# Attention with relations: row maxima turned twelve rows at a time, each head's three picked by ones in the stack of k

## The chip, the cores and the metric

The kernel runs on one core of one Trainium2 chip. The metric is the device time of one execution in microseconds (us). TensorE is the matrix engine (PE in the profile, its loads of the stationary operand PEld), VectorE is DVE, ScalarE is ACT, GpSimd is POOL, and SyncE (SP) issues most transfers.

## The reference

Sixteen graphs of 512 nodes with 128 features go through two layers. The change touches only the attention of the first:

```python
q = (src @ Wq + bq).reshape(Bb, Nn, h, dh).transpose(0, 2, 1, 3)    # 16 x 8 heads x 512 x 16
k = (src @ Wk + bk).reshape(Bb, Nn, h, dh).transpose(0, 2, 1, 3)
scores = jnp.einsum('bhid,bhjd->bhij', q, k) / np.sqrt(dh)
attn = jax.nn.softmax(scores, axis=-1)
for r in range(Wv.shape[0]):
    v_r = (src @ Wv[r] + bv[r]).reshape(Bb, Nn, h, dh).transpose(0, 2, 1, 3)
    out = out + jnp.einsum('bhij,bhjd->bhid', attn * (adj_matrix == r)[:, None], v_r)
attn_out = out.transpose(0, 2, 1, 3).reshape(Bb, Nn, Dm) @ Wo + bo
```

Behind it come a layer norm, a feed-forward part with gelu and a layer norm, and then a second encoder: two rounds of graph attention, a layer norm, a feed-forward part with relu, a layer norm.

## The kernel before

The program has two stages. `attention` works through all 16 batches and leaves its results in DRAM; `encoders` does the rest. `attention` is written a second time for adjacency values beyond 0 and 1, behind a flag; with these inputs that copy (`general=True`) doesn't run.

**Scores in parts.** q and k are split into three bf16 parts each. Six products of parts are summed by stacking them on the partitions: `q_stack` and `k_stack` hold 6 x 16 = 96 rows (`KROWS`) for each of 8 heads and 512 nodes. There are two of each stack, for even and odd batches. The parts go out to DRAM and come back as stacks by twelve transfers a batch (`load_stacks`, `load_rows`, on SP; at the start six of them on ScalarE's queue).

**Row maxima.** Softmax needs the largest score of each row of queries. `natural` computes the scores with the queries on the partitions, from the 96 rows, two chunks of 128 queries at a time into the two banks of `nat_ps`; VectorE reduces each over its 512 columns into `row_max` (`take_nat`). When the four heads of a group g have all their chunks, `split_max` on VectorE makes the negated maxima into three bf16 parts in four small steps, `max_part` [128, chunk, head, 3]. `turn_max` on TensorE then turns them onto the partitions, one transpose for each head and chunk, 16 in all, with the three columns of a head as the stationary operand and the identity as the moving one. They land in partitions 96 to 98 of `nat_ps`, heads 0 and 1 of the group in one bank, heads 2 and 3 in the other. ScalarE copies the first two (`take_max` L425) and VectorE the other two (`take_max` L582) into rows 96 to 98 (`MROWS` = 3) of the same heads in `q_stack`. Rows 96 to 98 of `k_stack` are ones, written once by VectorE at the start (L538). `scores` multiplies 99 rows (`STACK`) and so gets score minus row maximum, with the keys on the partitions, into `st_ps`; ScalarE takes the exponential (`exp_pair`, L453).

**Units.** A batch is cut into 8 units u: group g = u // 4, key chunk u % 4. In a unit, VectorE masks heads 0 and 1 (`mask_unit`, L592) and GpSimd heads 2 and 3 (`mask_pair`, L342) of the probabilities with the adjacency; TensorE gathers with the values, once with the plain probabilities (denominators and relation 0) and once with the masked ones (`gather`, L827). The order on each engine is written out by hand and tied by semaphores:

- The second group (g = 1) of batch b is turned in unit 3 of batch b, and the first group (g = 0) of batch b + 1 in unit 7 of batch b. For batch 0 the first group is turned ahead of all units.
- On TensorE a turn stands behind the plain gather of the unit before and ahead of its masked gather. The next `natural` (L796) waits for both copies of the maxima, since it overwrites the bank; `scores` of the new group waits for them as well.
- On VectorE the copy L582 comes first in units 3 and 7, then what is left of the reading of projections (`take_v`, L552; in unit 3 only), then the mask L592, then the reductions L561.
- On ScalarE the copy L425 stands between the two exponentials of unit 2 and of unit 6. In unit 6 the second part of q and k of batch b + 2 (`take_rest`, L407) is ahead of it. GpSimd's `split_rest` (L333, 1024 elements on 128 partitions, two inputs) waits for L407 and makes the third part. There is no L407 and no L333 for b + 2 in the last two batches.
- The start: ScalarE issues three loads of weights, loads its table and waits for x turned (`take_x`, L396). Then come q and k (`take_qk`, L403), their splitting, the store of the parts, the loads of the stacks, and the first `natural`. VectorE starts with the two memsets of L538 and then prepares the values' weights. GpSimd starts with the two identities (`make_identities`, L1008 and L1010) and then fills `v_stat` (L307, L308).

Of the kernel before, what the change touches and what calls it, by code (L numbers as in the profile page):

```python
# [5 lines left out]
F32 = mybir.dt.float32  # L6
BF16 = mybir.dt.bfloat16
I32 = mybir.dt.int32
ALU = mybir.AluOpType
ACT = mybir.ActivationFunctionType  # L10
AX_X = mybir.AxisListType.X

P = 128
HEADS = 8
DH = 16
N = 512
D = 128
CH = N // P
HG = 2
HPG = HEADS // HG  # L20
# [3 lines left out]
PARTS = [(0, 0), (1, 0), (2, 0), (0, 1), (1, 1), (0, 2)]  # L24
KROWS = len(PARTS) * DH
MROWS = 3
STACK = KROWS + MROWS
SCALE = float(DH) ** -0.5
NEG = -9000000000000000.0

# [23 lines left out]
def attention(nc, B, x, adj, weights, attn_dram, neg_dram, part_dram, consts, ahead, flag, general):  # L54
# [22 lines left out]
    ident_f, ident_b = consts["ident_f"], consts["ident_b"]  # L77

    with phase(nc) as (ctx, sems):
        def sb(name, shape, dt):  # L80
            return ctx.enter_context(nc.sbuf_tensor(f"{name}_{tag}", shape, dt))

        def sem(name):
            return sems.new(f"{name}_{tag}")
# [14 lines left out]
        qk_rest = sb("qk_rest", [P, 2, N], F32)  # L99
        q_stack = [sb(f"q_stack{p}", [STACK, HEADS, N], BF16) for p in range(2)]  # L100
        k_stack = [sb(f"k_stack{p}", [STACK, HEADS, N], BF16) for p in range(2)]
        v_stat = [sb(f"v_stat{p}", [P, CH, T, HEADS, 32], F32) for p in range(2)]
# [3 lines left out]
        max_part = sb("max_part", [P, CH, HPG, MROWS], BF16)  # L106
# [15 lines left out]
        def bank(name):  # L122
            return ctx.enter_context(nc.psum_tensor(f"{name}_{tag}", [P, 512], F32))

        st_ps = ctx.enter_context(nc.psum_tensor(f"st_ps_{tag}", [P, 4, 512], F32))
        nat_ps = ctx.enter_context(nc.psum_tensor(f"nat_ps_{tag}", [P, 2, 512], F32))
        out_ps = bank("out_ps")
        misc = bank("misc")
        max_ps = nat_ps[KROWS:STACK, :, :].rearrange("p a n -> p (a n)").bitcast(BF16).rearrange("p (h n) -> p h n", h=HPG)
        miscb = misc[:].bitcast(BF16)  # L130

        zeroed, made = sem("zeroed"), sem("made")
        first_rest, first_part1 = sem("first_rest"), sem("first_part1")
        ahead_in, late_in, bias_ready = sem("ahead_in"), sem("late_in"), sem("bias_ready")
        half_ready, ones_ready, other_ready, counted, flag_ready = (
# [6 lines left out]
        v_ready, stack_ones, v_fill = sem("v_ready"), sem("stack_ones"), sem("v_fill")  # L142
# [11 lines left out]
        max_turned, max_ready, max2_ready = sem("max_turned"), sem("max_ready"), sem("max2_ready")  # L154
# [146 lines left out]
        def _(pool):  # L301
            if not general:
                make_identities(nc, pool, consts, zeroed, made)
            for p in range(2):


                nc.gpsimd.memset(v_stat[p][:, :, 0, :, :], 0.0 if general else 1.0).then_inc(v_fill, 1)  # L307
                nc.gpsimd.memset(v_stat[p][:, :, 1:, :, :], 0.0).then_inc(v_fill, 1)  # L308
# [80 lines left out]
        def _(act):  # L389
            nc.scalar.dma_start(wv[:], Wv[0:NV].rearrange("r p n -> p r n")).then_inc(wv_in, 16)  # L390
            nc.scalar.dma_start(bv_rows[:], bv[0:NV].partition_broadcast(P)).then_inc(wv_in, 16)
            nc.scalar.dma_start(wo[:], Wo).then_inc(wv_in, 16)

            def take_x(n):
                act.wait_ge(x_turned, n + 1)
                nc.scalar.activation(xT[:], misc[:], ACT.Copy).then_inc(xT_ready, 1)  # L396
# [25 lines left out]
            def take_max(n, p, g):  # L422

                act.wait_ge(max_turned, n * HG + g + 1)
                nc.scalar.activation(q_stack[p][KROWS:STACK, g * HPG:g * HPG + 2, :], max_ps[:, 0:2, :],  # L425
                                     ACT.Copy).then_inc(max_ready, 1)

            def take_out(n, g):
                act.wait_ge(gathered, (n * UNITS + (g + 1) * CH) * R)
# [52 lines left out]
            def step(b, p, first=False, last=False, b2=True, b3=True):  # L482
                for u in range(UNITS):
# [24 lines left out]
                    if u == 2:  # L508
                        take_max(b, p, 1)
# [24 lines left out]

        @block.vector
        def _(dve):
            for p in range(2):
                nc.vector.memset(k_stack[p][KROWS:STACK, :, :], 1.0).then_inc(stack_ones, 1)  # L538
            if not general:
                dve.wait_ge(wv_in, 16 * 3)  # L540
                nc.vector.tensor_tensor(wv[:, 1, :], wv[:, 1, :], wv[:, 0, :], ALU.subtract).then_inc(v_ready, 1)
# [37 lines left out]
            def take_max(n, p, g):  # L579

                dve.wait_ge(max_turned, n * HG + g + 1)
                nc.vector.tensor_copy(q_stack[p][KROWS:STACK, g * HPG + 2:(g + 1) * HPG, :],  # L582
                                      max_ps[:, 2:4, :]).then_inc(max2_ready, 1)

            def mask_unit(b, p, u, pair, r, first=False):
                i = (b * UNITS + u) * R + r
# [38 lines left out]
            if not general:  # L625
# [3 lines left out]
                for t in range(2):  # L629
                    dve.wait_ge(first_part1, t + 1)  # L630
                    last = nc.vector.tensor_tensor(qk_part[:, 2, t], qk_rest[:, t], qk_part[:, 1, t], ALU.subtract)
# [101 lines left out]
        def _(pe):  # L733
# [23 lines left out]

            def turn_max(n, g):
                pe.wait_ge(max_parts, n * HG + g + 1)
                for h in range(HPG):  # L760
                    for c in range(CH):
                        last = nc.tensor.transpose(max_ps[:, h, c * P:(c + 1) * P], max_part[:, c, h, :], ident_b[:])
                last.then_inc(max_turned, 1)

            def turn_out(n, g):
# [234 lines left out]
            for c in range(CH):  # L1000
                last = nc.tensor.transpose(st_ps[:, 0, c * P:(c + 1) * P], z_first[:, c, :], ident_f[:])
# [3 lines left out]
def make_identities(nc, pool, consts, zeroed, made):  # L1005
    for k, name in enumerate(("ident_f", "ident_b")):
        m = consts[name]
        nc.gpsimd.memset(m[:], 0.0).then_inc(zeroed, 1)  # L1008
        pool.wait_ge(zeroed, k + 1)
        nc.gpsimd.affine_select(out=m[:], in_=m[:], compare_op=ALU.not_equal, fill=1.0, base=0,  # L1010
                                pattern=[[-1, P]], channel_multiplier=1).then_inc(made, 1)


def feed_forward_loads(sp, w1_sb, w2_sb, w1, w2, loaded):
# [755 lines left out]
def encoders(nc, B, x, attn_dram, F, h_dram, neg_dram, gat_weights, out, consts, ahead):  # L1770

    with phase(nc) as (ctx, sems):
        t_ff_ps, t_y_ps, t_z1_ps, t_z2_ps, h_stored, t_sync, t_gpsimd, t_scalar, t_tensor, t_vector = encoder_tail(
            nc, ctx, sems, B, x, attn_dram, F, h_dram, consts, ahead)
        g_first_loads, g_sync, g_gpsimd, g_scalar, g_tensor, g_vector = gat_encoder(
            nc, ctx, sems, B, h_dram, neg_dram, gat_weights, out, consts, (t_ff_ps, t_y_ps, t_z1_ps, t_z2_ps), h_stored)
        block = ctx.enter_context(nc.Block())

        def in_turn(tail, gat):

            next(tail)
            next(gat)
            next(tail)
            next(gat)

        @block.sync
        def _(sp):
            t_sync(sp, g_first_loads)
            g_sync(sp)

        @block.gpsimd
        def _(pool):
            next(t_gpsimd(pool))
            next(g_gpsimd(pool))

        @block.scalar
        def _(act):
            in_turn(t_scalar(act), g_scalar(act))

        @block.tensor  # L1800
        def _(pe):
            in_turn(t_tensor(pe), g_tensor(pe))

        @block.vector
        def _(dve):
            in_turn(t_vector(dve), g_vector(dve))


def program(nc, inputs, out):
    x, adj = inputs["x"], inputs["adj"]  # L1810
    B = x.shape[0]

    def layer(prefix, names):
        return [inputs[f"{prefix}_{name}"] for name in names.split()]

    attn_dram = nc.dram_tensor("attn", (B, P, CH, D), F32, kind="Internal").ap()
    neg_dram = nc.dram_tensor("neg", (B, P, CH, N), BF16, kind="Internal").ap()
    part_dram = nc.dram_tensor("part", (P, 3, 2, N), BF16, kind="Internal").ap()
    h_dram = nc.dram_tensor("h", (B, P, N), F32, kind="Internal").ap()
    attention_weights = layer("L0_gnn", "Wq bq Wk bk Wv bv Wo")  # L1820

    with ExitStack() as ctx:
        consts = {}
        for name, dt, width in (("ident_f", F32, P), ("ident_b", BF16, P), ("dist_max", F32, 1), ("neg_half", F32, CH)):
            consts[name] = ctx.enter_context(nc.sbuf_tensor(name, [P, width], dt))
        flag = ctx.enter_context(nc.sbuf_tensor("flag", [1, 1], I32))
        tail_weights = layer("L0_gnn", "bo W1 b1 W2 b2 g1 beta1 g2 beta2")
        F = tail_weights[1].shape[1]

        ahead = {"weights": tail_weights}  # L1830
        for name, shape in (("w1", [P, F]), ("w2", [P, F // P, D]), ("bo_rows", [P, D]), ("cols", [P, 5]), ("b1_col", [P, F // P]),
                            ("beta1_b2", [P, 1]), ("yT", [P, N]), ("yT_b2", [P, N]), ("z1_ahead", [P, CH, D])):
            ahead[name] = ctx.enter_context(nc.sbuf_tensor(f"t_{name}", shape, F32))
        attention(nc, B, x, adj, attention_weights, attn_dram, neg_dram, part_dram, consts, ahead, flag, general=False)
        with nc.If(nc.values_load(flag[:], min_val=0, max_val=P) != 0):
            attention(nc, B, x, adj, attention_weights, attn_dram, neg_dram, part_dram, consts, ahead, flag, general=True)
        encoders(nc, B, x, attn_dram, F, h_dram, neg_dram,
                 layer("L1_gnn", "W1 a1 W2 a2 w_ff1 b_ff1 w_ff2 b_ff2 g_ln1 b_ln1 g_ln2 b_ln2"), out, consts, ahead)
# [21 lines left out]
```

## Time and profile before

| | |
|---|---|
| runs, median (lowest to highest) | 1263.95 us (1262.98 to 1268.14), 3 runs |
| profiled execution: time, span | 1263.89 us, 1262.1 us |
| busy: PE, DVE, ACT, POOL | 1145.3, 958.7, 757.7, 614.6 us |
| turning the maxima on PE (L762) | 512 instructions, 34.2 us |
| the copies behind it (L425 ACT, L582 DVE) | 32 each, 32.5 and 22.3 us |

The span goes from the first to the last instruction; the execution's own time is 1.8 us longer. Busy time of PE counts pipelined matrix instructions by a modelled end, so a busy PE isn't PE at its peak. "Idle before" a group is the time in which its engine did nothing just ahead of it, with what ended the wait; an instruction that has been issued but cannot yet get at its data counts as busy.

### The profile page before, as it was taken

The numbers are of one execution on the slowest core, as the hardware profiler recorded it, in microseconds if no ns is written. First come the engines' busy times: TensorE is split into PE (matmuls) and PEld (weight loads), VectorE is DVE, ScalarE is ACT, GpSimd is POOL, SyncE is SP. The second block draws the span as 40 slices with busy tenths as digits, with TensorE's granted clock in tenths as the row PEclk, the third lists the DMA queues.
The fourth block names the chain that finished last, engine by engine and source line by source line (L and its number), as shares of the span: only waits on it lengthen the run. The fifth ranks groups of instructions, "written<-read, shape, count | busy, mean of one in ns | idle before, by whom it ended". The sixth has DMA issues, their size and how long they took to land. (4 is left out here: it accounts for less than half of the span.)

```text
span 1262.1 us, 23071 instructions
## 1 busy us (share of the span) xinstructions
PE 1145.3 (91%) x7052; PEld 576.0 (46%) x7052; DVE 958.7 (76%) x2181; ACT 757.7 (60%) x1130; POOL 614.6 (49%) x455
## 2 busy tenths in 40 slices
PE   4889999999999999999999886999869999999995
PEld 1323333333333333333333334777636767667664
DVE  5888888888888888888888883555568787877862
ACT  3566666667666666666766644555456665766651
POOL 3456566665565656656556423656112424233343
PEclk7799999999999999999999997999989999999998
DMA  7425534552652553455265112223222323233110
GB/s 170 94 80 114 92 101 91 108 103 71 141 91 79 112 91 101 90 108 102 73 134 92 45 43 78 84 91 120 90 83 93 106 78 100 75 100 107 60 51 25
DMA packets 88377, 115.81 MB, mean 92 GB/s; under 512 B 9856, under 2 KB 61440, under 8 KB 88320
## 3 DMA queue, kind: packets, MB, share of 16 engines
q1 hardware_dynamic: 87280, 114.40, 37.3%
q10 hardware_dynamic: 1040, 0.72, 0.3%
q8 instruction: 27, 0.44, 0.2%
q14 instruction: 30, 0.25, 0.1%
HBM read 81.54 MB, written 33.55 MB: 91 GB/s over the span
## 5 line engine op out<-in xcount | busy, mean ns | idle before, releaser
L561 DVE TENSOR_REDUCE row_max_f<-nat_ps_f 128x1 f32<-128x512 f32 x512 | 327.6, 684 | 75.9 <-PE nat_ps_f L796 74.0
L342 POOL TENSOR_TENSOR masked_f<-probs_f,maskT_f 128x1024 f32<-128x1024 f32 x123 | 261.9, 2129 | 243.8 <-DVE masked_f L592 109.6
L453 ACT ACTIVATE probs_f<-st_ps_f 128x1024 f32<-128x1024 f32 x256 | 251.3, 1023 | 83.5 <-PE st_ps_f L809 82.4
L796 PE MATMUL nat_ps_f<-k_stack_f,q_stack_f 96*128 96x512 bf16 x512 | 167.5, 392 | 40.1 <-DVE row_max_f L561 19.1
L592 DVE TENSOR_TENSOR masked_f<-probs_f,maskT_f 128x1024 f32<-128x1024 f32 x123 | 164.8, 1340 | 0.5
L827 PE MATMUL out_ps_f<-masked_f,v_stat_f 128*32 128x512 f32 x1024 | 141.6, 603 | 0.5 <-DVE masked_f L603 0.5
L796 PEld LDWEIGHTS nat_ps_f<-k_stack_f,q_stack_f 96*128 96x128 bf16 x512 | 40.3, 98 | 211.8 <-DVE row_max_f L561 144.1
L827 PE MATMUL out_ps_f<-probs_f,v_stat_f 128*32 128x512 f32 x1024 | 136.3, 604 | 0.5
L809 PE MATMUL st_ps_f<-q_stack_f,k_stack_f 99*128 99x512 bf16 x512 | 134.3, 381 | 0.3
L1533 ACT ACTIVATE g_E<-g_tm,g_neg_top 128x512 f32<-128x512 f32 x128 | 90.7, 711 | 18.1 <-DVE g_neg_top L1711 8.0
L323 POOL TENSOR_SCALAR adj_is_f<-adj_in_f 128x512 bf16<-128x512 int32 x64 | 95.6, 1495 | 4.8 <-DMA adj_in_f<-in_adj 4.8
L1701 DVE SCALAR_TENSOR_TENSOR g_tm<-t_ff_ps,g_col,g_a 128x512 f32<-128x512 f32 x128 | 86.8, 742 | 12.1 <-ACT g_col L1520 7.6
L1707 DVE CUSTOM_DVE_ANT_0 g_tm<-g_tm,g_neg 128x512 f32<-128x512 f32 x128 | 80.6, 687 | 0.0
L809 PEld LDWEIGHTS st_ps_f<-q_stack_f,k_stack_f 99*128 99x128 bf16 x512 | 47.6, 98 | 60.9 <-issue 13.4
L1619 PE MATMUL t_z_ps<-g_E,g_whs 128*128 128x512 f32 x128 | 62.3, 633 | 9.8 <-POOL g_whs L1466 9.8
L1253 PE MATMUL t_ff_ps<-t_yT,t_w 128*128 128x512 f32 x128 | 59.9, 612 | 10.1 <-issue 9.1
L1244 PE MATMUL t_y_ps<-t_w,t_gT 128*128 128x128 f32 x512 | 65.0, 275 | 0.0
L1664 PE MATMUL t_y_ps<-g_w_ff,g_rT 128*128 128x128 f32 x512 | 65.0, 275 | 0.0
L1631 PE MATMUL t_z_ps<-g_whs,g_E 128*128 128x128 f32 x512 | 65.0, 275 | 0.0
L1631 PEld LDWEIGHTS t_z_ps<-g_whs,g_E 128*128 128x128 f32 x512 | 62.2, 192 | 4.3 <-issue 4.3
L1664 PEld LDWEIGHTS t_y_ps<-g_w_ff,g_rT 128*128 128x128 f32 x512 | 62.6, 193 | 0.0
L1244 PEld LDWEIGHTS t_y_ps<-t_w,t_gT 128*128 128x128 f32 x512 | 62.2, 192 | 0.3 <-issue 0.3
(167 smaller groups left out, 1835.2 us busy)
## 6 DMA issues: line engine op xcount, KB each, us to landing
adj_in_f<-in_adj SPq DMA_DIRECT2D x16, 1024.0 KB, 5.3
g_neg<-neg SPq DMA_DIRECT2D x32, 512.0 KB, 3.4
part<-qk_part_f SPq DMA_DIRECT2D x16, 768.0 KB, 3.3
q_stack_f<-part SPq DMA_DIRECT2D x90, 128.0 KB, 4.5
k_stack_f<-part SPq DMA_DIRECT2D x90, 128.0 KB, 7.3
neg<-neg_out_f SPq DMA_DIRECT2D x16, 512.0 KB, 8.6
x_in_f<-in_x SPq DMA_DIRECT2D x16, 256.0 KB, 2.8
attn<-attn_sb_f SPq DMA_DIRECT2D x16, 256.0 KB, 2.0
```

What stands on the lines that cost most here:

```text
L323: nc.gpsimd.tensor_scalar(adj_is[:, rows], adj_in[:, rows], value, None, op).then_inc(adj_cast, 1)
L342: nc.gpsimd.tensor_tensor(masked[:, u % 2, 2:4, :], probs[:, u % 2, 2:4, :], maskT[p][:, 0, u % CH, :].rearrange("p (a n) -> p a n", a=1). ...
L453: nc.scalar.activation(probs[:, u % 2, 2 * pair:2 * pair + 2, :], st_ps[:, 2 * pair:2 * pair + 2, :], ACT.Exp, scale=SCALE).then_inc(exp_d ...
L561: nc.vector.tensor_reduce(row_max[:, g, k // 2, c:c + 1], nat_ps[:, j, :], AX_X, ALU.max).then_inc(nat_used, 1)
L592: nc.vector.tensor_tensor(masked[:, slot, 2 * pair:2 * pair + 2, :], probs[:, u % 2, 2 * pair:2 * pair + 2, :], maskT[p][:, r, u % CH, :]. ...
L796: nc.tensor.matmul(nat_ps[:, j, :], q_stack[p][0:KROWS, h, c * P:(c + 1) * P], k_stack[p][0:KROWS, h, :], start=True, stop=True).then_inc( ...
L809: last = nc.tensor.matmul(st_ps[:, 2 * pair + i, :], k_stack[p][0:STACK, h, jc * P:(jc + 1) * P], q_stack[p][0:STACK, h, :], start=True, s ...
L827: done = nc.tensor.matmul(out_ps[32 * i:32 * i + 32, :], v_stat[p][:, jc, t, g * HPG + i, :], src[:, i, :], start=(jc == 0 and t == 0), st ...
L1244: last = nc.tensor.matmul(y_ps[p][:, c, :], gT[p][:, f, c * P:(c + 1) * P], w2_sb[:, f, :], start=False, stop=(f == FC - 1))
L1533: nc.scalar.activation(E[l][:, c, :], tm[l][:, c, :], ACT.Exp, bias=neg_top[l][:, c:c + 1], accum_out=sums[l][:, c:c + 1]).then_inc(exp_do ...
L1631: last = nc.tensor.matmul(o_ps[:, i, :], E[1][:, c, i * P:(i + 1) * P], whs[1][:, c, :], start=False, stop=(c == CH - 1))
L1664: last = nc.tensor.matmul(y_ps[:, i, :], rT[:, f, i * P:(i + 1) * P], w_ff2_sb[:, f, :], start=False, stop=(f == FC - 1))
```

## The change

The four heads' parts of the maxima are turned together, 12 columns in one transpose for each chunk, and the same is done again for the second bank: 8 transposes in place of 16. The 12 turned rows land in partitions 96 to 107. ScalarE copies all 12 rows of the first bank into rows 96 to 107 of `q_stack` for two heads, reading them twice; VectorE does the same from the second bank for the other two. So each head of `q_stack` has the maxima of all four heads of its group. `k_stack` has ones in a head's own three of these rows and zeros in the nine others, so that `scores`, now over 108 rows, adds only its own. The pattern is built by GpSimd at the start in a constant `own` [128, 8] (`make_own_rows`), and copied over 512 columns into `k_stack` by VectorE (first stack) and ScalarE (second stack), in place of the two memsets.

```diff
-STACK = KROWS + MROWS
+STACK = KROWS + HPG * MROWS
...
-        max_ps = nat_ps[KROWS:STACK, :, :].rearrange("p a n -> p (a n)").bitcast(BF16).rearrange("p (h n) -> p h n", h=HPG)
+        max_ps = nat_ps[KROWS:STACK, :, 0:N // 2].bitcast(BF16)
...
+        own_rows = consts["own"][KROWS:STACK, :].rearrange("p (h a) -> p h a", a=1).broadcast_to([STACK - KROWS, HEADS, N])
...
                 make_identities(nc, pool, consts, zeroed, made)
+                make_own_rows(nc, pool, consts["own"], own_made)
...
             nc.scalar.dma_start(wo[:], Wo).then_inc(wv_in, 16)
+            if not general:
+                act.wait_ge(own_made, 3)
+            nc.scalar.activation(k_stack[1][KROWS:STACK, :, :], own_rows, ACT.Copy).then_inc(stack_ones, 1)
...
-                nc.scalar.activation(q_stack[p][KROWS:STACK, g * HPG:g * HPG + 2, :], max_ps[:, 0:2, :],
-                                     ACT.Copy).then_inc(max_ready, 1)
+                nc.scalar.activation(q_stack[p][KROWS:STACK, g * HPG:g * HPG + 2, :],
+                                     max_ps[:, 0:1, :].broadcast_to([HPG * MROWS, 2, N]), ACT.Copy).then_inc(max_ready, 1)
...
-            for p in range(2):
-                nc.vector.memset(k_stack[p][KROWS:STACK, :, :], 1.0).then_inc(stack_ones, 1)
+            if not general:
+                dve.wait_ge(own_made, 3)
+            nc.vector.tensor_copy(k_stack[0][KROWS:STACK, :, :], own_rows).then_inc(stack_ones, 1)
...
                 nc.vector.tensor_copy(q_stack[p][KROWS:STACK, g * HPG + 2:(g + 1) * HPG, :],
-                                      max_ps[:, 2:4, :]).then_inc(max2_ready, 1)
+                                      max_ps[:, 1:2, :].broadcast_to([HPG * MROWS, 2, N])).then_inc(max2_ready, 1)
...
-                for h in range(HPG):
+                for half in range(2):
                     for c in range(CH):
-                        last = nc.tensor.transpose(max_ps[:, h, c * P:(c + 1) * P], max_part[:, c, h, :], ident_b[:])
+                        last = nc.tensor.transpose(max_ps[:, half, c * P:(c + 1) * P], max_part[:, c].rearrange("p h s -> p (h s)"),
+                                                   ident_b[:])
...
+def make_own_rows(nc, pool, own, own_made):
+
+    view = own[:].rearrange("p (g h) -> p g h", g=HG)
+    nc.gpsimd.memset(own[:], 1.0).then_inc(own_made, 1)
+    pool.wait_ge(own_made, 1)
+    nc.gpsimd.affine_select(out=view, in_=view, compare_op=ALU.is_ge, fill=0.0, base=-KROWS,
+                            pattern=[[0, HG], [-MROWS, HPG]], channel_multiplier=1).then_inc(own_made, 1)
+    pool.wait_ge(own_made, 2)
+    nc.gpsimd.affine_select(out=view, in_=view, compare_op=ALU.is_ge, fill=0.0, base=KROWS + MROWS - 1,
+                            pattern=[[0, HG], [MROWS, HPG]], channel_multiplier=-1).then_inc(own_made, 1)
```

## Rows read from the trace of the kernel before

**Rows 1.** Two stretches: length, busy PE, PEld, DVE, ACT, POOL; clock, DMA share.
```profile
46.00:400.00 354.00, 330.13 (x2140) 118.02 (x2139) 298.11 (x463) 228.01 (x265) 213.37 (x111) 1.00 0.47 100
...
766.00:1262.00 496.00, 456.08 (x2630) 327.44 (x2630) 329.65 (x1194) 285.00 (x582) 185.11 (x218) 0.97 0.27 85
```

**Rows 2.** Groups by line: busy us, mean ns of one, idle before and releasers.
```profile
L796 PE MATMUL nat_ps_f<-k_stack_f,q_stack_f 96*128 96x512 bf16 x512 | 167.5, 392 | 40.1 <-DVE row_max_f L561 19.1 <-ACT q_stack_f L425 11.3 <-DMA q_stack_f<-part 7.1
...
L809 PE MATMUL st_ps_f<-q_stack_f,k_stack_f 99*128 99x512 bf16 x512 | 134.3, 381 | 0.3
...
L762 PE MATMUL nat_ps_f<-ident_b,max_part_f 128*3 128x128 bf16 x512 | 34.2, 221 | 15.8 <-DVE max_part_f L576 15.7
```

**Rows 3.** Timeline, second-group turn of batch 6: start us, length us, what, idle before.
```profile
334.30 0.89 PE L762 MATMUL nat_ps_f<-ident_b,max_part_f 128*3 128x128 bf16 x13 [0.29 <-DVE max_part_f L576]
...
335.40 1.02 ACT L425 ACTIVATE q_stack_f<-nat_ps_f 3x1024 bf16<-3x1024 bf16 x1 [2.22 <-PE nat_ps_f L762]
335.40 0.70 DVE L582 COPY q_stack_f<-nat_ps_f 3x1024 bf16<-3x1024 bf16 x1 [1.15 <-PE nat_ps_f L762]
...
336.46 1.22 DVE L592 TENSOR_TENSOR masked_f<-probs_f,maskT_f 128x1024 f32<-128x1024 f32 x1
...
336.61 0.60 PE L796 MATMUL nat_ps_f<-k_stack_f,q_stack_f 96*128 96x512 bf16 x2 [0.40 <-ACT q_stack_f L425]
...
337.60 1.28 DVE L561 TENSOR_REDUCE row_max_f<-nat_ps_f 128x1 f32<-128x512 f32 x2
```

**Rows 4.** Timeline, first-group turn in unit 7 of batch 5.
```profile
312.57 2.14 POOL L333 TENSOR_TENSOR qk_part_f<-qk_rest_f,qk_part_f 128x1024 bf16<-128x1024 f32 x1 [1.22 <-ACT qk_part_f L407]
...
313.18 0.70 DVE L582 COPY q_stack_f<-nat_ps_f 3x1024 bf16<-3x1024 bf16 x1 [1.15 <-PE nat_ps_f L762]
313.91 1.87 DVE L592 TENSOR_TENSOR masked_f<-probs_f,maskT_f 128x1024 f32<-128x1024 f32 x1
...
315.82 2.49 DVE L561 TENSOR_REDUCE row_max_f<-nat_ps_f 128x1 f32<-128x512 f32 x4
...
316.56 0.39 PE L796 MATMUL nat_ps_f<-k_stack_f,q_stack_f 96*128 96x512 bf16 x1 [0.66 <-DVE row_max_f L561]
```

**Rows 5.** Timeline of VectorE, masks behind the first and last of 14 such turns.
```profile
88.78 1.78 DVE L592 TENSOR_TENSOR masked_f<-probs_f,maskT_f 128x1024 f32<-128x1024 f32 x1
...
674.30 1.78 DVE L592 TENSOR_TENSOR masked_f<-probs_f,maskT_f 128x1024 f32<-128x1024 f32 x1
```

**Rows 6.** Timeline, TensorE's loads behind the second-group turn of batch 0.
```profile
67.03 0.11 PEld L796 LDWEIGHTS nat_ps_f<-k_stack_f,q_stack_f 96*128 96x128 bf16 x2 [2.16 <-DMA k_stack_f<-part]
```

**Rows 7.** Timeline of VectorE, mask behind the turn in unit 7 of batch 14.
```profile
717.32 1.23 DVE L592 TENSOR_TENSOR masked_f<-probs_f,maskT_f 128x1024 f32<-128x1024 f32 x1
```

**Rows 8.** Timeline of the start and of the very first turn.
```profile
1.18 0.29 POOL L1010 TENSOR_SCALAR_AFFINE_SELECT ident_f<-ident_f 128x128 f32<-128x128 f32 x1 [0.25 <-POOL ident_f L1008]
...
1.77 0.29 POOL L1010 TENSOR_SCALAR_AFFINE_SELECT ident_b<-ident_b 128x128 bf16<-128x128 bf16 x1
...
2.31 1.28 ACT L396 ACT_TABLE_LOAD   x1 [2.31 <-issue]
...
5.85 0.60 ACT L396 ACTIVATE xT_f<-misc_f 128x512 f32<-128x512 f32 x1 [2.26 <-PE misc_f L738]
...
5.92 3.47 DVE L538 MEMSET k_stack_f<- 3x4096 bf16 x1 [0.80 <-issue]
...
6.59 2.04 PE L743 MATMUL misc_f<-xT_f,wq_f 128*128 128x512 f32 x2 [0.78 <-DMA bk_col_f<-in_L_gnn_bk]
...
20.25 1.91 ACT L446 ACTIVATE adj_dist_f<-adj_in_f 128x2048 bf16<-128x2048 int32 x1 [7.21 <-issue]
...
25.70 1.03 PE L796 MATMUL nat_ps_f<-k_stack_f,q_stack_f 96*128 96x512 bf16 x2 [7.15 <-DMA q_stack_f<-part]
...
42.88 1.02 ACT L425 ACTIVATE q_stack_f<-nat_ps_f 3x1024 bf16<-3x1024 bf16 x1 [0.31 <-PE nat_ps_f L762]
```

More of the change, by code:

```diff
@@ L128, in attention @@
         misc = bank("misc")
-        max_ps = nat_ps[KROWS:STACK, :, :].rearrange("p a n -> p (a n)").bitcast(BF16).rearrange("p (h n) -> p h n", h=HPG)
+        max_ps = nat_ps[KROWS:STACK, :, 0:N // 2].bitcast(BF16)
         miscb = misc[:].bitcast(BF16)
-        zeroed, made = sem("zeroed"), sem("made")
+        own_rows = consts["own"][KROWS:STACK, :].rearrange("p (h a) -> p h a", a=1).broadcast_to([STACK - KROWS, HEADS, N])
+        zeroed, made, own_made = sem("zeroed"), sem("made"), sem("own_made")
         first_rest, first_part1 = sem("first_rest"), sem("first_part1")
@@ L1823, in program @@
         consts = {}
-        for name, dt, width in (("ident_f", F32, P), ("ident_b", BF16, P), ("dist_max", F32, 1), ("neg_half", F32, CH)):
+        for name, dt, width in (("ident_f", F32, P), ("ident_b", BF16, P), ("dist_max", F32, 1), ("neg_half", F32, CH),
+                                ("own", F32, HEADS)):
             consts[name] = ctx.enter_context(nc.sbuf_tensor(name, [P, width], dt))
```

## Prediction

> **What bounds the kernel now.** I read the stretches first, then the groups by line, and then the timeline around each place that the change touches. In the attention stage, from 46 to 400 us, TensorE is busy 330.13 of 354 us at full clock and VectorE 298.11, and in the encoder stage, from 766 us on, TensorE leads again with 456.08 of 496 [rows 1]. The encoder stage has none of the changed instructions, so I count nothing there. In attention the reader should not see one busy engine but a relay. TensorE turns the maxima 32 times, as 512 matrix instructions of 221 ns each that overlap [rows 2]. Around each turn both TensorE and VectorE stand still, so it lies on the path at first sight. Whether shortening it pays depends on what comes next, and the two kinds of turn differ.
>
> *Second-group turn* (heads 4 to 7, unit 3 of a batch). At 334.30 TensorE has waited 0.29 us for the last VectorE step. VectorE has then waited 1.15 us when its copy starts at 335.40, ScalarE starts its copy at the same time, the next mask follows on VectorE at 336.46 for a plain 1.22 us, and TensorE's next `natural` waits 0.40 us for ScalarE's copy [rows 3]. Nothing here waits for a third party.
>
> *First-group turn* (heads 0 to 3 of the next batch, unit 7). VectorE's copy starts at 313.18 and its mask at 313.91, but the mask takes 1.87 us, not 1.22. GpSimd runs L333 from 312.57 for 2.14 us, to 314.71; the mask ends at 315.78, 1.07 after that. The reduction starts at 315.82, and TensorE waits 0.66 us for it at 316.56 [rows 4]. So the mask did its work only when GpSimd was done, and 0.8 us of standing still (314.71 less 313.91) are hidden in its busy time. L333 was released by ScalarE's L407, which stands ahead of the turn in ScalarE's order, so it doesn't move with the turn. All 14 such turns from 88.78 to 674.30 look so, with masks of 1.78 to 1.88 us [rows 5].
>
> **The change, part by part.**
>
> *Turning.* 16 transposes become 8, with 12 stationary columns in place of 3 and the same 128 moving columns. Thirteen of them take 0.89 us and one takes 0.22 [rows 2, 3], so the step is (0.89 - 0.22)/12 = 0.056 us. The eight left out are worth 8 x 0.056 = 0.45 us per turn. The wider load of weights could lengthen the step. The loads of 96 and 99 rows by 128 columns allow matrix instructions of 392 and 381 ns with 512 columns, and tell nothing against it [rows 2]; the bound is no gain at one end, 0.45 at the other, and I take 0.45, since 128 moving columns stay.
>
> *Where it pays.* Sixteen second-group turns. In 15 of them all waiters move by 0.45: 6.75 us. In batch 0 TensorE's next `natural` waits 2.16 us of load time for a transfer of the k stack, not for ScalarE [rows 6], so nothing there. Of the 16 first-group turns, 14 are followed by the mask behind L333: it would start at 313.46 in place of 313.91 and end at 315.78 as before, and reductions, GpSimd's next mask and TensorE's `natural` hang on it. Nothing there: 14 x 0.45 = 6.3 us are lost. The turn at the end of batch 14 has no L333 beside it (its mask takes 1.23) [rows 7]: 0.45. The very first turn leaves ScalarE idle for only 0.31 us, as its copies of q and k end just before [rows 8]: 0.3. Sum 6.75 + 0.45 + 0.3 = 7.5 us.
>
> By the Trainium skill (SBUF — State Buffer, Who interferes with whom), VectorE with two SBUF inputs and GpSimd share a port pair that is an exclusive lock for the whole instruction, and the other one stands still. The trace agrees: 1.07 us of mask are left when L333 ends. By that rule the 14 turns give nothing, as summed here; if the pair merely shared its rate, they would give 14 x 0.45 more.
>
> *The copies behind the turn.* ScalarE reads one half of the turned rows twice and writes 12 partitions; the length stays at 1024 elements, so 1.02 us stays [rows 3]. VectorE's copy is also 1024 elements, 0.70 now [rows 3]. The trace shows no copy that reads its row twice. Lower bound 0.70; upper bound the 1.22 us of a mask with as many elements [rows 3]. I take 0.70, as types, memory and inner row are the same.
>
> By the Trainium skill (Vector Engine (DVE) Microarchitecture Reference, section 5.1 on performance modes) the packed mode asks for two-byte operands with an inner step of one, and a row read again and again kept its mode. No row here shows that. By that rule the sum stays; at the other bound it is that of the slow rival below.
>
> *Scores.* The stack of k and q has 108 rows in place of 99. `natural` with 96 rows takes 392 ns and `scores` with 99 takes 381 [rows 2]: rows cost nothing. Zero.
>
> *The start.* Two memsets of k's rows leave VectorE, the second of which runs from 5.92 for 3.47 us. One 12 x 4096 copy comes to VectorE, one to ScalarE, and three small GpSimd instructions ahead of both. On GpSimd the identities end at 1.77 + 0.29 = 2.06. Three instructions on 8 columns, none longer than the 0.29 that a select takes on 128, with a hand-over of 0.25 ahead of each select, end by 2.06 + 3 x 0.29 + 2 x 0.25 = 3.4 (estimate). GpSimd's fills of v_stat follow and have time. VectorE's copy at the mask's rate (1.22/1024) would take 4.9 us and end at 8.3, ahead of the 9.39 at which its memsets end now: nothing. Even a few us behind GpSimd's fills would still meet a q path that is itself late, below.
>
> ScalarE has no such cover. Its table load ends at 2.31 + 1.28 = 3.59, and its first copy, of x turned, starts at 5.85 when TensorE has it; now 4096 elements go in between. Its row of 2048 elements took 1.91 us and that of 1024 took 1.02, so 4096 take 1.91 + 2048 x 0.00087 = 3.7 us: from 3.6 to 7.3. The x copy is 1.4 us late, and with it q's projection at 6.59, the split, the store of the parts, all twelve loads of a stack behind it on SP's and ScalarE's queues, and the first `natural` [rows 8]. I take 1.4; q's projection waits for a bias column until just when x is ready, so that hides at most 0.1. Lower bound 0 (at 2048 elements' 1.91 it would end at 5.5, before 5.85); upper bound 2.7, if the table load comes only after the wait for GpSimd (1.28 more).
>
> *Sum.* The profiled execution took 1263.89 us on a span of 1262.1. 1263.89 - 7.5 + 1.4 = 1257.8 us, span 1256.0. The median of the runs, 1263.95, is the same within 0.1.
>
> **The rivals.**
>
> *All turns pay.* The masks behind L333 end earlier too, since L333 or the mask itself gives way: 6.3 us more, 1251.5. For it: VectorE and TensorE both idle at these turns. Against it: 14 masks that end 1.07 after L333. Chance 0.10.
>
> *The second-group gain is taken back.* Each batch could be set by something that doesn't move, as in batch 0 by a transfer of a stack. Then only the start's 1.4 and the 0.75 of the two single turns stay: 1263.89 + 1.4 - 0.75 = 1264.5. Against it: from batch 1 on, TensorE's wait at this place is for ScalarE [rows 3]. Chance 0.12.
>
> *Slower: the doubled read halves VectorE's copy.* At 1.22 in place of 0.70 the copy costs 0.52 and the turn gives 0.45, on the very engine whose reductions follow without a gap at 337.60 [rows 3]. 16 x 0.07 = 1.1 us more, plus 1.4: 1266.4. At the first-group turns it is covered, ending 313.95 before 314.71. It decides from a copy of about 1.06 us, where 0.45 less 0.36 over 15 turns just pays the start. Chance 0.06.
>
> *Forecast.* Chance 0.68, for 1256.4 (start free) to 1259.1 (start 2.7). The rest, 0.04, for a start or a clock that behaves otherwise.
>
> **How the numbers follow.** About 0.5%, or 6.3 us, is what a measurement of this kernel can tell from no change: 1257.6. The forecast lies on that line, slightly above. Faster by more: 0.10 from the first rival and 0.42 of the forecast's 0.68, about 0.29, with a little of the rest: 0.40. Within: the forecast's other part 0.39, the second rival, the third: 0.55. Slower by over 0.5%: 0.05. The range, 1251.5 to 1263.5, takes in the first rival and all of the forecast's bounds and leaves out most of the other two.
>
> **What the changed profile would show.** 256 turning matrix instructions in place of 512; from a turn's first instruction to ScalarE's copy about 0.65 us in place of 1.10. VectorE's copy at 0.70 (1.2: third rival). At first-group turns masks of about 2.3 us, ending 1.07 after L333 (1.8: first rival). A batch lasting some 44.5 us in place of 45.0 (44.1: first rival; 45.0: second). Copy of x at about 7.3 and first `natural` at 27.1 in place of 25.70. The encoder stage keeps its length. I would be wrong above all if the cost at the start isn't carried through to the first `natural`, or if a step of 0.056 us doesn't hold for 12 stationary columns.

## The result and the profile after

The changed kernel takes 1259.27 us (median of 6 runs, 1257.72 to 1261.04) against 1265.74 of the kernel before (6 runs, 1262.98 to 1268.14). The ratio is 0.9949, with a 95% interval of 0.9932 to 0.9966: 6.5 us less. The forecast was 1257.8 against 1263.89, a ratio of 0.9952. Here and below, a ratio compares fast runs alone; an execution over 1.5% above the fastest of its kernel is left out. The profiled execution is the slowest of the six, 1261.04 us on a span of 1259.3. So the two profiles, taken at 1262.1 and 1259.3, show only 2.8 of the 6.5 us, and the first question is where the rest is.

The groups by line, as in [rows 2]: busy us, mean ns of one, idle time before them and what ended it.
```profile
L804 PE MATMUL nat_ps_f<-k_stack_f,q_stack_f 96*128 96x512 bf16 x512 | 169.4, 397 | 44.6 <-DVE row_max_f L568 23.6 <-ACT q_stack_f L431 11.3 <-DMA q_stack_f<-part 7.1
L817 PE MATMUL st_ps_f<-q_stack_f,k_stack_f 108*128 108x512 bf16 x512 | 134.9, 382 | 0.3
L769 PE MATMUL nat_ps_f<-ident_b,max_part_f 128*12 128x128 bf16 x256 | 20.0, 222 | 16.6 <-DVE max_part_f L583 16.6
```
Half the turning instructions are gone at the same 222 ns, and 108 rows cost what 99 did. But TensorE now idles 23.6 us ahead of `natural` for VectorE's reductions, where it idled 19.1 [rows 2].

The timeline of the second-group turn of batch 6 (start us, length us, what, idle before), the place of [rows 3]:
```profile
335.44 0.45 PE L769 MATMUL nat_ps_f<-ident_b,max_part_f 128*12 128x128 bf16 x5 [0.30 <-DVE max_part_f L583]
...
335.73 0.33 PE L769 MATMUL nat_ps_f<-ident_b,max_part_f 128*12 128x128 bf16 x3
...
336.09 1.02 ACT L431 ACTIVATE q_stack_f<-nat_ps_f 12x1024 bf16<-12x1024 bf16 x1 [1.78 <-PE nat_ps_f L769]
336.09 0.70 DVE L589 COPY q_stack_f<-nat_ps_f 12x1024 bf16<-12x1024 bf16 x1 [0.70 <-PE nat_ps_f L769]
...
337.17 1.22 DVE L599 TENSOR_TENSOR masked_f<-probs_f,maskT_f 128x1024 f32<-128x1024 f32 x1
...
337.31 0.60 PE L804 MATMUL nat_ps_f<-k_stack_f,q_stack_f 96*128 96x512 bf16 x2 [0.40 <-ACT q_stack_f L431]
...
338.30 1.28 DVE L568 TENSOR_REDUCE row_max_f<-nat_ps_f 128x1 f32<-128x512 f32 x2
```
From the turn's first instruction to the copies it is 0.65 us in place of 1.10, both copies keep their length, and everything behind them moves along: `natural` 1.87 us behind the turn's start in place of 2.31.

The first-group turn in unit 7 of batch 5, as in [rows 4]:
```profile
313.23 0.44 PE L769 MATMUL nat_ps_f<-ident_b,max_part_f 128*12 128x128 bf16 x5 [0.66 <-DVE max_part_f L583]
...
313.71 2.13 POOL L336 TENSOR_TENSOR qk_part_f<-qk_rest_f,qk_part_f 128x1024 bf16<-128x1024 f32 x1 [1.22 <-ACT qk_part_f L413]
...
313.88 0.70 DVE L589 COPY q_stack_f<-nat_ps_f 12x1024 bf16<-12x1024 bf16 x1 [0.70 <-PE nat_ps_f L769]
...
314.61 2.32 DVE L599 TENSOR_TENSOR masked_f<-probs_f,maskT_f 128x1024 f32<-128x1024 f32 x1
...
316.96 2.48 DVE L568 TENSOR_REDUCE row_max_f<-nat_ps_f 128x1 f32<-128x512 f32 x4
...
317.71 0.39 PE L804 MATMUL nat_ps_f<-k_stack_f,q_stack_f 96*128 96x512 bf16 x1 [1.10 <-DVE row_max_f L568]
```
The copy starts earlier against L336, the mask grows from 1.87 to 2.32 us, and it still ends 1.09 after L336 (316.93 less 315.84). The 0.44 us taken from the turn come back as TensorE's wait, 1.10 in place of 0.66. This is where the idle time of the groups by line grows.

The start, as in [rows 8]:
```profile
2.37 1.28 ACT L398 ACT_TABLE_LOAD   x1 [2.37 <-issue]
...
2.74 5.68 DVE L545 CAST k_stack_f<-own 12x4096 bf16<-12x4096 f32 x1 [2.74 <-POOL own L1030]
...
3.66 3.61 ACT L398 ACTIVATE k_stack_f<-own 12x4096 bf16<-12x4096 f32 x1
...
7.30 0.60 ACT L402 ACTIVATE xT_f<-misc_f 128x512 f32<-128x512 f32 x1
...
27.58 1.04 PE L804 MATMUL nat_ps_f<-k_stack_f,q_stack_f 96*128 96x512 bf16 x2 [7.06 <-DMA q_stack_f<-part]
```
ScalarE's copy delays that of x from 5.85 to 7.30, and the first `natural` comes 1.88 us later. VectorE's copy took longer than the forecast's 4.9. GpSimd's four fills of `v_stat` ran beside it, the last of them:
```profile
5.33 0.95 POOL L311 MEMSET v_stat_f<- 128x1024 f32 x1
```
That fill ends at 6.28 and the copy 2.14 us behind it.

To find the missing time I cut the span at the first instruction of each of the 32 turns. The first turn comes at 42.98 in place of 41.30 (+1.68), and the next one 0.53 closer behind it: the copies start 1.05 us behind the start of the very first turn in place of 1.58. Of the 15 stretches that begin at a second-group turn, 13 last 22.32 to 22.34 us in place of 22.77 to 22.79, and the other two lose 0.50 and 0.46. The 14 that begin at a pinned first-group turn keep their 22.1 to 22.4 us, except three: 23.80, 23.52 and 23.68. The last, of batch 15, loses 0.45. Gains 13 x 0.45 + 0.50 + 0.46 + 0.45 = 7.26, losses in the three 1.40 + 1.32 + 1.32 = 4.04, behind the last turn 0.75 less, the encoder stage unchanged. 1.68 - 0.53 - 7.26 + 4.04 - 0.75 = -2.8, the difference of the spans. The windows around one of the three (length, busy PE, PEld, DVE, ACT, POOL, granted clock, DMA share, GB/s):
```profile
176.50:179.50 3.00, 2.59 (x21) 0.99 (x22) 2.26 (x3) 2.52 (x3) 2.13 (x1) 1.00 0.00 0
179.50:182.90 3.40, 1.88 (x12) 0.35 (x10) 3.25 (x5) 2.88 (x3) 2.12 (x1) 0.99 0.57 231
182.90:186.30 3.40, 3.40 (x14) 0.33 (x10) 2.10 (x3) 0.00 (x0) 0.00 (x0) 0.50 0.71 123
186.30:189.70 3.40, 3.31 (x20) 1.45 (x20) 2.70 (x6) 2.33 (x3) 2.85 (x2) 1.00 1.15 130
```
In the third row TensorE's granted clock is 0.50, its level of 1.2 GHz, and it finishes 14 instructions in the whole stretch. The row above holds the wait behind a first-group turn. In batch 0 both kernels have a stretch at half clock, as every profile here has; from the second turn to the last the kernel before has none in its profile. So the profiled execution gives back 4 us in a way that the forecast left to its last 0.04, "a start or a clock that behaves otherwise". Such a stretch is called a fall below, and those counted lie behind the second turn or a later one.

The pause alone doesn't decide whether the clock falls. Here is another first-group turn of the changed kernel with no fall behind it, and then the same place in the kernel before:
```profile
316.40:319.90 3.50, 2.19 (x13) 0.46 (x12) 3.01 (x5) 2.67 (x3) 2.13 (x1) 1.00 0.55 225
```
```profile
315.20:318.70 3.50, 2.63 (x14) 0.57 (x14) 3.07 (x5) 2.93 (x4) 2.13 (x1) 1.00 0.55 225
```
Taken over the same 3.4 us behind each of the 14 pinned turns, TensorE is busy 1.9 to 2.3 us in the changed kernel, whether the clock falls behind it or not, and 2.4 to 2.6 in the kernel before.

### The profile page after: what moved, and what is told of

Read it like the earlier page. It is cut to its first block and busy times, and to the rows that moved or that the text cites. A ratio compares the mean times of both kernels' runs of the same rounds, so it can differ in the third digit from the quotient of the medians.

```text
span 1259.3 us, 22563 instructions
## 1 busy us (share of the span) xinstructions
PE 1135.8 (90%) x6796; PEld 562.2 (45%) x6796; DVE 962.7 (76%) x2180; ACT 760.9 (60%) x1131; POOL 614.3 (49%) x458
## 5 line engine op out<-in xcount | busy, mean ns | idle before, releaser
L804 PE MATMUL nat_ps_f<-k_stack_f,q_stack_f 96*128 96x512 bf16 x512 | 169.4, 397 | 44.6 <-DVE row_max_f L568 23.6
L599 DVE TENSOR_TENSOR masked_f<-probs_f,maskT_f 128x1024 f32<-128x1024 f32 x123 | 170.6, 1387 | 0.5
L817 PE MATMUL st_ps_f<-q_stack_f,k_stack_f 108*128 108x512 bf16 x512 | 134.9, 382 | 0.3
L817 PEld LDWEIGHTS st_ps_f<-q_stack_f,k_stack_f 108*128 108x128 bf16 x512 | 47.8, 98 | 61.3 <-issue 14.2
```

What stands on the lines that cost most here:

```text
L599: nc.vector.tensor_tensor(masked[:, slot, 2 * pair:2 * pair + 2, :], probs[:, u % 2, 2 * pair:2 * pair + 2, :], maskT[p][:, r, u % CH, :]. ...
L804: nc.tensor.matmul(nat_ps[:, j, :], q_stack[p][0:KROWS, h, c * P:(c + 1) * P], k_stack[p][0:KROWS, h, :], start=True, stop=True).then_inc( ...
L817: last = nc.tensor.matmul(st_ps[:, 2 * pair + i, :], k_stack[p][0:STACK, h, jc * P:(jc + 1) * P], q_stack[p][0:STACK, h, :], start=True, s ...
```

## The experiments

Theory: the gain comes from the second-group turns alone, 0.45 us each; the first-group turns are pinned by GpSimd's instruction; part of the gain is given back where the clock falls behind a first-group turn that leaves TensorE emptier. Rival: the falls are chance and hit every kernel alike. For the start, the theory is that ScalarE's copy reaches the end with 1.4 us.

**The changed kernel again.** No edit.

> The changed kernel again, for comparison with the three beside it. In its first profile each second-group turn brought 0.43 to 0.46 us, none of the first-group turns in front of L336 brought anything, the start cost 1.7, and three stretches of 3.4 us at half clock, each some us behind a first-group turn, cost 1.3 to 1.4 each. Theory A (the clock's fall in the steady part is chance): times 0.5% below the kernel before, and this profile has another number of such stretches, at other turns. Theory B (the shorter turn brings them on every time at the same places): three again at the same turns.

1260.52 us (12 runs), ratio 0.9962 (0.9948 to 0.9976). Again three falls, each 5 to 7 us behind the start of a first-group turn, but at other turns (270.7, 540.4 and 584.8 in place of 182.9, 227.2 and 363.8). Where they fall isn't fixed; their number and kind of place repeated.

**Each turn's eight transposes done twice, by group.**
```diff
-                for half in range(2):
+                for half in (0, 1, 0, 1) if g == 1 else (0, 1):
```


> The changed kernel with its 8 transposes issued twice (16 again) at the second-group turns alone. Theory (only second-group turns are on the path): 0.45 us lost in each of 15 batches, 6.8 us above the changed kernel, so within 0.1% of the kernel before. Rival (both kinds of turn pay alike, half of the gain each): 3.5 us above the changed kernel.

1268.32 us (12 runs), 1.0035 (1.0017 to 1.0053). Stretches that begin at a second-group turn are back at 22.77, the others unchanged: the gain is gone. It stands 7.8 us above the changed kernel measured beside it, where 6.8 were expected. It also stands 3.6 above the kernel before, where at most 1.3 were: the start's loss stays, and the profile has four falls, all behind first-group turns.

With `g == 0` in place of `g == 1`:

> The changed kernel with its 8 transposes issued twice at the first-group turns alone. Theory (14 of these turns are covered by GpSimd's L336, behind whose end the mask finishes): at most 1 us above the changed kernel, from the very first turn and the one of batch 14, and in the profile masks of 1.87 us in place of 2.32 behind these turns. Rival (both kinds pay alike): 3.5 us above, or 6.8 if these are the ones that pay.

1258.63 us (9 runs), 0.9959 (0.9940 to 0.9977). Eight more instructions at each of the 14 pinned turns cost nothing: stretches from second-group turns last 22.33, those from pinned turns 22.1 to 22.5. At the last first-group turn, which isn't pinned, they cost 0.45 (20.19 in place of 19.74). The mask is back at its old length:
```profile
353.22 0.70 DVE L589 COPY q_stack_f<-nat_ps_f 12x1024 bf16<-12x1024 bf16 x1 [1.15 <-PE nat_ps_f L769]
...
353.95 1.87 DVE L599 TENSOR_TENSOR masked_f<-probs_f,maskT_f 128x1024 f32<-128x1024 f32 x1
```
From the second turn to the last there is no fall of the clock. The windows at the place of the one shown above:
```profile
177.00:180.40 3.40, 2.35 (x13) 0.47 (x12) 2.73 (x5) 2.84 (x3) 2.13 (x1) 1.00 0.57 231
180.40:183.80 3.40, 3.40 (x19) 1.13 (x17) 3.17 (x5) 1.06 (x2) 0.52 (x1) 1.00 0.90 146
```
TensorE was busy 2.35 us of that stretch in place of 1.88, and the next ran at full clock. The median is 1.9 us below that of the changed kernel measured beside it.

**ScalarE's copy of the ones out of the way of x.** Its wait and its instruction move behind the measuring of the adjacency, at L472.
```diff
-            if not general:
-                act.wait_ge(own_made, 3)
-            nc.scalar.activation(k_stack[1][KROWS:STACK, :, :], own_rows, ACT.Copy).then_inc(stack_ones, 1)
...
+                act.wait_ge(own_made, 3)
+            nc.scalar.activation(k_stack[1][KROWS:STACK, :, :], own_rows, ACT.Copy).then_inc(stack_ones, 1)
```


> The changed kernel with ScalarE's 12 x 4096 copy moved from ahead of x's copy to behind its loads of the k stack, where it waits for transfers. Theory (this copy alone makes the start late): the copy of x at 5.9 us, the first natural at 25.8 in place of 27.58, and 1.5 to 1.9 us less than the changed kernel. Rival (the start's delay is given back later, as a transfer sets the pace in batch 0): the same time as the changed kernel.

1259.13 us (10 runs), 0.9955 (0.9937 to 0.9973). That is 1.4 below the median of the changed kernel, nearly what the theory wanted, but within the scatter of both. The copy of x is back at 6.05 and the first `natural` at 26.32. Over all profiles the first `natural` comes at 27.2 in the mean with ScalarE's copy ahead (8 profiles, 26.56 to 27.79) and at 25.8 without (6 profiles, 25.29 to 26.32): the 1.4 us are real there. At the second turn the means are 63.9 and 62.9, but the profiles of either kind scatter by 3 us or more there. Whether the 1.4 us reach the end stays open.

**The kernel before again,** one profile, to see whether it is free of falls.

> The kernel before, for a second profile of it. Theory (shortening the first-group turn, which saves no time there, is what lets TensorE's clock fall some us behind it): no stretch at half clock between the first and the last turn, or one at most, as in the first profile of it, against 3, 3, 4 and 1 in the four profiles of kernels whose first-group turns have 8 transposes. Rival (chance): two to four here too.

1269.06 us, with two falls behind first-group turns, 1.1 and 1.3 us each. That missed: the falls are not brought in by the change. Only their number could be.

**L333 moved out of the mask's way.** In the kernel before, `split_rest` goes from unit 6 to unit 7, behind that unit's mask on GpSimd.
```diff
-                    if u == 6 and b2:
+                    if u == 7 and b2:
```


> The kernel before with GpSimd's split_rest (L333) moved from unit 6 to behind its mask of unit 7, so that it no longer runs beside VectorE's mask at a first-group turn. Theory (L333 holds that mask up by 0.65 us in 14 batches): masks of 1.22 us there, 0.5 to 0.65 us less a batch, 7 to 9 us less than the kernel before, ratio about 0.994. Rival (something else sets the pace there): no change.

1283.00 us (5 runs; a sixth took 1301.36), 1.0154 (1.0105 to 1.0203): slower, where I expected faster. Half of it held. The mask behind the first-group turn is short and the stretch behind it is 0.63 us shorter, 21.57 in place of 22.20:
```profile
315.36 1.22 DVE L592 TENSOR_TENSOR masked_f<-probs_f,maskT_f 128x1024 f32<-128x1024 f32 x1
...
339.14 0.60 PE L796 MATMUL nat_ps_f<-k_stack_f,q_stack_f 96*128 96x512 bf16 x2 [2.11 <-DMA k_stack_f<-part]
```
But L333 starts 5.3 us behind the turn's start in place of 0.5, and with it come the store of the parts and the next batch's stack. The second row shows who pays, a wait for the stack that TensorE doesn't have in batch 6 of the kernel before. TensorE's waits from 46 to 736 us (us in total, times, longest):
```profile
PE nat_ps_f L796 <- DMA k_stack_f<-part: 26.1, 13, 2.7
```
In the kernel before the last transfer of a stack lands 4.0 to 5.2 us ahead of the `natural` that needs it (14 batches), so the move of 4.8 us uses that up. I had counted on a unit and more.

**The same move in the changed kernel.**

> The changed kernel with the same move of split_rest. Theory (the first-group turn pays once nothing holds the mask): beyond the 7 to 9 us of the move, first-group turns now bring 0.3 to 0.45 us each as well, so 4 to 6 us more than the change brings without the move, and with TensorE idle for less time behind that turn the stretches at half clock become fewer: ratio about 0.985 to 0.989. Rival (the turn pays only at the second group whatever L333 does): the two changes just add, ratio about 0.990.

1282.03 us (6 runs), 1.0124 (1.0095 to 1.0153). Slower for the same reason, so the ratio of 0.985 to 0.989 was missed, but the stretch behind a first-group turn is 21.12 us, 0.45 less than in the kernel before with the same move. So a first-group turn pays exactly what a second-group one does as soon as its mask isn't held. This pair settles the pinning. Its seven falls of the clock, where fewer were expected, are all behind second-group turns, where TensorE now stands up to 3.2 us for the stack:
```profile
PE nat_ps_f L804 <- DMA k_stack_f<-part: 33.5, 15, 3.2
```

**That and the free start.**

> The changed kernel with the move of split_rest and with ScalarE's 12 x 4096 copy behind its loads of the k stack. Theory: 1.3 us less than the changed kernel with the move of split_rest alone, ratio about 0.984 to 0.988, the fastest so far. Rival (the start is given back in batch 0): the same as without it.

1276.48 us (6 runs, 1271.48 to 1286.35), 1.0100 (1.0062 to 1.0138), so this ratio was missed too. Copy of x at 5.67, first `natural` at 25.50, and the late stacks still set the time. It is 5.6 us below the median without the free start, with a scatter too wide to find 1.3 us in.

**First-group turns with 24 transposes.**
```diff
-                for half in range(2):
+                for half in (0, 1) * (3 if g == 0 else 1):
```


> The changed kernel with its 8 transposes issued three times (24) at first-group turns. At 24 the copy behind the turn would start 0.45 us later than in the kernel before, the mask 0.35 us ahead of L336's end, so 14 of these turns still cost nothing and the very first and the one of batch 14 cost 0.9 each against the changed kernel. Theory (TensorE left with less to do around a turn that pays nothing is what lets the clock fall behind it): no stretch at half clock between the first and the last turn, and a time 1 to 3 us below the changed kernel. Rival (chance): two to four such stretches, and 1 to 2 us above the changed kernel.

1259.29 us (6 runs), 0.9942 (0.9919 to 0.9964). Of the stretches behind the pinned turns nine are unchanged and five 0.07 to 0.2 us longer, so the cover holds 16 transposes and nearly 24. The masks are down to 1.3 to 1.4 us and end at the same distance behind L336. No fall behind a first-group turn, one behind the second turn of the run, where a stack was late.

**16 transposes at first-group turns, 8 at the others, and the free start.** The edits of two experiments above together.

> The changed kernel with 16 transposes at first-group turns as before and ScalarE's 12 x 4096 copy behind its loads. Theory: the gains of the two edits add, 1.2 us from the start and some 2 from fewer stretches at half clock, so a ratio of 0.993 to 0.995, and no more than one such stretch in its profile. Rival: neither can be told from the changed kernel.

1257.22 us (6 runs, 1254.12 to 1259.62), 0.9925 (0.9907 to 0.9942), the lowest median of all. The interval overlaps that of the changed kernel's first measurement, and lies below that of its second; they were not run on one chip side by side. There are no falls from the second turn to the last, and the start reads
```profile
5.85 0.60 ACT L399 ACTIVATE xT_f<-misc_f 128x512 f32<-128x512 f32 x1 [2.20 <-PE misc_f L744]
...
22.55 3.61 ACT L473 ACTIVATE k_stack_f<-own 12x4096 bf16<-12x4096 f32 x1
```

**Two more profiles for the count of falls,** of the changed kernel and of the one with first-group turns doubled.

> The changed kernel, for another profile of it. Theory of the clock: two to four stretches at half clock between first and last turn, each 4 to 7 us behind a first-group turn. Rival (chance): none or one.

> The changed kernel with 16 transposes at first-group turns, for another profile of it. Theory of the clock: none or one such stretch. Rival (chance): two to four.

1261.54 us with two falls behind first-group turns and one behind the second turn of the run; 1258.39 us with none. The count behind first-group turns, in all profiles in which L333 (L336 after) stands where it stood: with 8 transposes there 3, 3, 4, 1 and 2, 13 in five profiles. With 16 or 24 there 0, 2, 0, 0, 0 and 0, 2 in six. Each makes its stretch 1.1 to 1.4 us longer. The very first turn is left out: there the clock is low in part of batch 0 in all of them. If chance alone decided which five of the eleven profiles are those with 8 transposes, only 3 of the 462 choices would have 13 falls or more.

Every execution, profiled or not, has its mean granted clock, and a fall takes 0.0014 from it. That mean is 0.9726 over 41 executions of changed kernels with 8 transposes at first-group turns, 0.9761 over 22 with 16 or 24, and 0.9736 over 52 of the kernel before. The first two differ by 0.0035, give or take 0.0026, as 2.6 falls would have it, though the clock at the start and in the encoders scatters as much. The change itself took away only 0.0010, give or take 0.0020, which is less than one fall, or two at most.

## Why the prediction was right, and where it missed

*The turn.* Eight transposes fewer by 0.056 us is 0.45, and every unpinned stretch shortened by 0.45 or 0.46 (once 0.50). The step held for 12 stationary columns, and no engine took it up.

*Where it pays.* Fourteen of the fifteen second-group turns counted on, and the last first-group turn, paid 0.45 each. The fifteenth is the last turn of all, behind which the profiles end 525.1 to 527.4 us later, too widely to see it. The run with second-group turns doubled lost as much. The very first turn gave 0.53 and not 0.3; TensorE's granted clock is 0.50 where it starts, in both kernels. Batch 0's second turn was to give nothing, since a transfer ends the wait there [rows 6]. Its stretch lost 0.50 all the same, but the wait for the transfer is still there:
```profile
67.69 0.11 PEld L804 LDWEIGHTS nat_ps_f<-k_stack_f,q_stack_f 96*128 96x128 bf16 x2 [2.10 <-DMA k_stack_f<-part]
```
The turn came 1.15 us later and the `natural` behind it, with the transfer, 0.66. So these 0.50 are no gain of the turn: the stretch is shorter because the turn came late.

*The pinned turns.* 14 x 0.45 lost, shown three ways: unchanged stretches and masks of 2.2 to 2.3 us, no cost when their transposes were doubled, and 0.45 each once the pin was taken away. The prediction's 0.8 us of standing still is read a little high. The mask is 0.65 longer than its plain 1.22, and the stretch lost 0.63 without L333 beside it. The trace agrees with the rule of the Trainium skill (SBUF — State Buffer, Who interferes with whom), an exclusive lock for the whole instruction: the mask ends 1.07 to 1.09 us behind GpSimd's instruction whether it began 0.3, 0.8 or 1.2 us before that one's end.

*The copies.* VectorE's read of a row twice kept 0.70 us and ScalarE's 1.02; the slow rival is out. The Trainium skill's statement that a row read again kept its mode (Vector Engine (DVE) Microarchitecture Reference, section 5.1) agrees with that 0.70.

*The start.* Copy of x at 7.30 as forecast, first `natural` later by 1.4 in the mean. That these 1.4 us are carried to the end was assumed and isn't shown. VectorE's own copy took 5.68 us in five profiles and 3.90 in six, not 4.9, under cover either way.

*What was missed.* The forecast had no term for falls of the clock between the turns. Kernels with 8 transposes at the pinned turns show 2.6 falls a profile there, at 1.3 us each. But the kernel before has falls too, none in one profile and two in the other, so the term would be 2 us by the profiles, and between nothing and some 3 by the clocks of all executions. The net of the sum fits the medians (-6.1 forecast, -6.5 measured and -4.2 when measured again) without it, and part of that is luck: it is open how much the falls take, and how much of the start's 1.4 never arrives. Both are inside the scatter of the runs (1258.7 to 1269.9 for the kernel before alone). That the emptier stretch causes the falls is suggested by the count, not proven: in the changed kernel most of the 14 places see none, though TensorE is as empty there.

*My own later reading* that the stacks had a unit of slack was wrong, and three experiments came out 11 to 18 us above the kernel before for it.

## What to carry to other kernels

Shortening a step pays only where everything behind it is free to move: look for an instruction nearby whose end doesn't move with the step, and whose neighbour is longer than its kind (1.87 us here for a plain 1.22). Take work off TensorE only on the path; where it stands in idle time anyway, removing it gained nothing here, and may bring more falls of the clock, which is not proven. Before moving an instruction off a collision, follow its transfers to who waits for them, and read how long before that they land.

## What the runs showed of the hardware

A turn with 12 stationary columns steps at 0.056 us as one with 3 does, the moving columns being 128 in both.

A copy of 12 x 4096 float32 into bfloat16 took 3.61 us on ScalarE. On VectorE, beside GpSimd's four fills, it took 5.68 in five profiles and 3.90 in six. In the five it ended 2.14 us behind the end of the fourth fill. In the six it ended 2.14 or 2.15 behind the end of the second, and the third fill took 3.10 in place of 0.95 and ended 0.90 behind the copy:
```profile
2.75 3.90 DVE L544 CAST k_stack_f<-own 12x4096 bf16<-12x4096 f32 x1 [2.75 <-POOL own L1029]
...
3.55 0.95 POOL L311 MEMSET v_stat_f<- 128x1024 f32 x1
4.45 3.10 POOL L310 MEMSET v_stat_f<- 128x1024 f32 x1
```
So copy and fills took turns here. By these rows the copy alone would take some 2.1 us on VectorE (estimate), less than on ScalarE; no run has it alone.

VectorE's mask and GpSimd's L333 meet in the same way. The mask ended 1.07 to 1.09 us behind L333, whenever it had started, at lengths of 1.42, 1.87 and 2.32 us, and took 1.22 alone. A copy of 1024 elements, two-byte rows in and out, took 0.70 on VectorE and 1.02 on ScalarE, read plainly or with each row twice.

TensorE's granted clock fell to 0.50, mostly for 3.4 us at a time, inside a stage in which it is over 90% busy, 4 to 7 us behind the start of a turn. At the pinned turns it was busy 1.9 to 2.6 of the 3.4 us around the wait before a fall, and as much where no fall came. Turns with repeated transposes had fewer falls behind them, at no cost in time at the pinned turns; that one brings the other isn't proven.
